# Conditioned attention on one core: the last seven units' order of work written out anew

**Profiler page.** The page is one execution under the profiler, slowest core; times in us unless marked ns, Lnnn a source line. Parts: engine busy times, 40 slices in busy tenths (PEclk is TensorE's granted clock), DMA queues, the critical chain, the costliest instruction groups (busy, mean ns, idle before and its releaser), DMA issues.

```text
span 158.0 us, 4112 instructions
## 1 busy us (share of the span) xinstructions
PE 151.8 (96%) x1050; PEld 139.3 (88%) x1050; DVE 134.1 (85%) x331; ACT 109.9 (70%) x353; POOL 126.1 (80%) x241
## 2 busy tenths in 40 slices
PE   7998899999999999999999999999999999998992
PEld 7954579889999999999999999999999999988891
DVE  1599978998888889888888888998888888978882
ACT  3248998988888888988888888898866654442210
POOL 7579798599999999998999999999999987872000
PEclk9999999999999999999999999999999999999999
DMA  5976111223233323333233332222211221222112
GB/s 162 293 240 182 19 23 19 50 50 87 76 79 82 86 51 85 82 83 86 53 82 83 83 82 80 52 49 50 52 44 24 50 50 46 51 51 54 42 37 100
DMA packets 28309, 12.04 MB, mean 76 GB/s; under 512 B 19008, under 2 KB 28160, under 8 KB 28288
## 3 DMA queue, kind: packets, MB, share of 16 engines
q1 hardware_dynamic: 27712, 11.21, 27.6%
q10 hardware_dynamic: 576, 0.59, 1.3%
HBM read 5.56 MB, written 4.19 MB: 62 GB/s over the span
## 4 chain that ended last, share of the span: by engine, by line
PE 84%; DVE 4%; POOL 3%; DMA 3%; issue 2%; ACT 1%; ACTq 1%; DVEq 0%; POOLq 0%
PE s_ps L882 17%; PE y_ps L960 17%; PE o_ps L945 15%; PE pt_ps L929 9%; PE qkv_even_ps L918 8%; PE qkv_odd_ps L918 8%; PE xt_ps L894 4%; DMA x_sb<-x 3%; PE qkv_odd_ps L909 3%; PE qkv_even_ps L909 2%; POOL k_rope_sb L359 1%; POOL h_sb L330 1%; DVE diff_sb L470 1%; DVE bn_sb L515 1%; PE xt_ps L945 1%
## 5 line engine op out<-in xcount | busy, mean ns | idle before, releaser
L370 POOL TENSOR_TENSOR q_rope_sb<-qk_sb,const_in_sb 128x512 f32<-128x512 f32 x29 | 37.3, 1285 | 0.0
L784 ACT ACTIVATE prob_t_sb<-pt_ps 128x512 f32<-128x512 f32 (+1 forms) x32 | 18.9, 592 | 21.6 <-PE pt_ps L929 21.6
L882 PE MATMUL s_ps<-k_bd_sb,q_t_sb 128*128 128x128 f32 x252 | 33.5, 276 | 0.1
L960 PE MATMUL y_ps<-v_bd_sb,prob_t_sb 128*128 128x68 f32 x252 | 32.1, 270 | 0.2 <-ACT prob_t_sb L784 0.2
L882 PEld LDWEIGHTS s_ps<-k_bd_sb,q_t_sb 128*128 128x128 f32 x252 | 30.7, 192 | 1.1 <-DVE q_t_sb L454 0.7
L960 PEld LDWEIGHTS y_ps<-v_bd_sb,prob_t_sb 128*128 128x128 f32 x252 | 30.9, 192 | 0.8 <-ACT prob_t_sb L784 0.4
L945 PE MATMUL o_ps<-w_o_sb,y_t_sb 128*128 128x256 f32 x120 | 30.9, 380 | 0.0
L945 PEld LDWEIGHTS o_ps<-w_o_sb,y_t_sb 128*128 128x128 f32 x120 | 21.9, 189 | 1.9
L470 DVE TENSOR_TENSOR diff_sb<-s_ps,max_sb 128x512 f32<-128x512 f32 (+1 forms) x32 | 21.7, 678 | 0.9
L463 DVE TENSOR_REDUCE max_sb<-s_ps 128x16 f32<-128x512 f32 (+1 forms) x32 | 20.8, 650 | 1.9 <-PE s_ps L882 1.7
L454 DVE STREAM_TRANSPOSE q_t_sb<-q_rope_sb 128x512 f32<-128x512 f32 x32 | 22.4, 699 | 0.0
(11 more groups left out here) (83 smaller groups left out, 263.2 us busy)
## 6 DMA issues: line engine op xcount, KB each, us to landing
out<-x_sb SPq DMA_DIRECT2D x32, 128.0 KB, 1.7
x_sb<-x SPq DMA_DIRECT2D x30, 128.0 KB, 2.1
k_bd_sb<-k_t_sb SPq DMA_DIRECT2D x124, 16.0 KB, 1.8
x_sb<-x ACTq DMA_DIRECT2D x2, 128.0 KB, 3.7
w_qkv_sb<-w_q_t SPq DMA_DIRECT2D x1, 256.0 KB, 4.5
w_o_sb<-w_o_t SPq DMA_DIRECT2D x1, 256.0 KB, 2.9
ada_sb<-ada_t SPq DMA_DIRECT2D x1, 192.0 KB, 3.0
ada_sb<-ada_t ACTq DMA_DIRECT2D x1, 192.0 KB, 3.2
```

Of the source, the lines that this page charges most:

```text
L370: pool.tensor_tensor(q_rope_sb[:, p].rearrange("p r s c -> p s r c"), qk_sb[:, p, 0:DQ].rearrange("p (r c) -> p r c", c=HD).unsqueeze(1).b ...
L784: act.activation(prob_t_sb[:, p].rearrange("p g q -> p (g q)")[:, cols], pt_bank(half)[:, cols], ACT.Exp, scale=SCALE).then_inc(exp_done, 1)
L882: last = pe.matmul(s_bank(half)[:, g * P:(g + 1) * P], q_t_sb[:, p, g * J:(g + 1) * J].rearrange("p j t -> p (j t)"), k_bd_sb[:, p, g].rea ...
L960: last = pe.matmul(y_blocks(half)[:, g // 2, g % 2], prob_t_sb[:, u % 2, g], v_bd_sb[:, u % V_BUFFERS, g], start=True, stop=True)
```

**Starting point.**

- time, median of 3 (lowest to highest): 160.28 us (159.64 to 160.43)
- profiled execution, its span: 159.74 us, 158.0 us
- TensorE busy over the span: 151.8 us (96%)
- VectorE, ScalarE, GpSimd busy: 134.1, 109.9, 126.1 us
- granted clock of TensorE: 1.00 throughout
- TensorE busy in 128-133, 133-138 us: 5.00, 5.00 of 5.00 us
- TensorE busy in 138-143, 143-148, 148-153 us: 4.70, 4.54, 4.76 of 5.00 us
- VectorE busy in the same three: 3.47, 4.47, 4.42 us
- VectorE idle before the reciprocal of unit 27, at 139.25 us: 1.05 us, ended by the heads product

**Reference program.**

```python
proj = t_emb @ W_ada.T + b_ada
scale, shift = (proj[:, :C], proj[:, C:])
h = (x - mu) * jax.lax.rsqrt(var + LN_EPS)
h = h * (1.0 + scale[:, None, :]) + shift[:, None, :]
q = (h @ Wq.T)                      # 16 heads
c_kv = h @ Wkd.T
k, v = c_kv @ Wku.T, c_kv @ Wvu.T   # 4 heads each
q = q * cos + _rotate_half(q) * sin
k = k * cos + _rotate_half(k) * sin
scores = jnp.einsum('bhtd,bhsd->bhts', q, k_exp) / jnp.sqrt(HEAD_DIM)
attn = jax.nn.softmax(scores, axis=-1)
y = jnp.einsum('bhts,bhsd->bhtd', attn, v_exp)
out = y.transpose(0, 2, 1, 3).reshape(B, T, C) @ Wo.T
return x + out
```

**Modification.** The loop of steps now ends before step 25 instead of step 28, and the work of steps 25 to 27 and of the end is written out for GpSimd, VectorE, ScalarE and TensorE in a new order. The operations, their tiles and their semaphores are the same; the list of the DMA queue is untouched. In the old order a step has on TensorE: scores(i), heads_out(i-1), qkv(i+3), project(i-2), diff_t(i), xhat_t(i+5); on VectorE: residual(i-3), q_turn(i+1), row_max(i), subtract_max(i), k_turn(i+2), inverse(i-1), divide(i-1), y_turn(i-1), mod(i+5).

```diff
@@ -46,7 +46,7 @@
 PLAIN = 8
 FIRST_STEP = 4
 
-TAIL = 28
+TAIL = 25
 WARM = 8
 
 
@@ -409,6 +409,18 @@
             shift(7)
             k_rope(6)
             steps(step)
+            shift(29)
+            q_rope(27)
+            h_low(29)
+            k_rope(28)
+            q_rope(28)
+            shift(30)
+            k_rope(29)
+            h_low(30)
+            shift(31)
+            q_rope(29)
+            k_rope(30)
+            h_low(31)
             q_rope(30)
             k_rope(31)
             q_rope(31)
@@ -626,35 +638,61 @@
             y_turn(2)
             mod(8)
             steps(step)
+            residual(22)
+            q_turn(26)
+            row_max(25)
+            subtract_max(25)
+            k_turn(27)
+            q_turn(27)
+            inverse(24)
+            mod(30)
+            residual(23)
+            divide(24)
+            row_max(26)
+            subtract_max(26)
+            k_turn(28)
+            y_turn(24)
+            inverse(25)
+            mod(31)
+            divide(25)
+            q_turn(28)
+            residual(24)
+            row_max(27)
+            k_turn(29)
+            subtract_max(27)
+            y_turn(25)
+            inverse(26)
+            row_max(28)
+            subtract_max(28)
+            residual(25)
+            divide(26)
             q_turn(29)
-            residual(25)
-            inverse(27)
-            row_max(28)
             k_turn(30)
             q_turn(30)
-            subtract_max(28)
+            inverse(27)
+            y_turn(26)
             divide(27)
             y_turn(27)
+            row_max(29)
             residual(26)
-            row_max(29)
             k_turn(31)
-            q_turn(31)
             subtract_max(29)
             inverse(28)
-            residual(27)
             divide(28)
             y_turn(28)
+            residual(27)
             row_max(30)
             subtract_max(30)
+            q_turn(31)
             inverse(29)
+            residual(28)
             divide(29)
-            residual(28)
             row_max(31, 0)
+            subtract_max(31, 0)
             y_turn(29)
             row_max(31, 1)
-            subtract_max(31, 0)
+            inverse(30)
             subtract_max(31, 1)
-            inverse(30)
             divide(30)
             y_turn(30)
             residual(29)
@@ -834,10 +872,23 @@
             norm(9)
             v_blocks(6)
             steps(step)
+            h_high(29)
+            qk_out(28)
+            exps(25)
+            v_blocks(28)
+            qk_out(29)
+            norm(31)
+            v_blocks(29)
+            exps(26)
+            h_high(30)
+            h_high(31)
+            qk_out(30)
+            exps(27)
             qk_out(31)
-            v_blocks(31)
+            v_blocks(30)
             exps(28)
             exps(29)
+            v_blocks(31)
             exps(30)
             exps(31, 0)
             exps(31, 1)
@@ -1009,25 +1060,42 @@
             xhat_t(8)
             diff_t(3)
             steps(step)
+            scores(25)
+            xhat_t(30)
+            qkv(28)
+            heads_out(24)
+            diff_t(25)
+            project(23)
+            scores(26)
+            qkv(29)
+            heads_out(25)
+            diff_t(26)
+            xhat_t(31)
+            project(24)
+            scores(27)
+            heads_out(26)
+            qkv(30)
             scores(28)
+            diff_t(27)
+            project(25)
+            qkv(31)
             heads_out(27)
-            qkv(31)
-            project(26)
             diff_t(28)
             scores(29)
+            project(26)
+            heads_out(28)
             project(27)
-            heads_out(28)
+            scores(30)
             diff_t(29)
-            scores(30)
+            project(28)
             heads_out(29)
-            project(28)
+            diff_t(30)
             scores(31, 0)
-            diff_t(30)
             scores(31, 1)
             heads_out(30)
             diff_t(31, 0)
+            project(29)
             diff_t(31, 1)
-            project(29)
             heads_out(31, 0)
             heads_out(31, 1)
             project(30)
```

**Outcome.** Faster: a run takes 0.73% less time than it did.

The changed kernel took 158.82 us (median of 16 runs, 158.27 to 161.34), the kernel before 160.16 us beside it (16 runs, 159.36 to 160.53). The ratio is 0.9927, 95% interval 0.9905 to 0.9950: faster by 0.7%, or 1.2 us by the ratio and 1.3 us by the medians. The profiled execution took 158.71 us, its span is 156.9 us. The run of 161.34 us was a slow one, over 1.5% above the fastest, and the ratio leaves it out.

What follows compares the result with a forecast made beforehand. TensorE was taken to bound the kernel; of at most 2.0 us in its tail, 1.2 us at two transposes were to come back: 160.3 less 1.2 is 159.1 us, range 158.2 to 160.5.

Steps and rivals of the forecast that it cites:

- The sum: From unit 28's scores to TensorE's end: 15.8 us of work in 17.8 us, so 2.0 us to be had at most.
- The two waits named: On TensorE, transposes of units 28 and 29 came 0.30 and 0.47 us late, then took 0.66 us instead of 0.44.
- the 1.2 us of the forecast: Time lost at the transposes of units 28 and 29, about 1.2 us, expected to come back.
- The reason given for the first wait: Unit 28's transpose, 0.30 us late: blamed on VectorE's 1.05 us before unit 27's reciprocal, with unit 28's maximum queued behind.
- The second wait: Unit 29's transpose, 0.47 us late: output projections standing between scores and transpose were to cover it.
- the other 0.8 us: Last unit's chain from scores to output, with little left to run beside it: 0.8 us, not expected back.
- The way to the other side: VectorE, in program order, waits for output projections: two stops of about 1 us would give 161.3 us; chance of slower 0.12.
- The feared stop: On VectorE, unit 26's residual, ahead of unit 29's subtraction, waits for an output projection: a stop of about 1 us.

**Why the prediction was right, and where its reasons were not.**

**The main cause.** The gain is 1.40 us in the tail: the stretch from the scores of unit 25 to TensorE's last product went from 30.65 to 29.25 us. About 1.2 us of it came back at the transposes of units 28 and 29, and what had held these was VectorE's order: the turn of a later unit's queries stood between the maximum and the subtraction that the transpose needs. With the turns of the queries of units 30 and 31 put behind the subtractions of units 28 and 29, and nothing else moved, both waits were gone; the kernel took 159.30 us, a ratio of 0.9943 (0.9918 to 0.9968), and the stretch 30.04 us. With the reciprocal of unit 27 put behind the subtraction of unit 28 as well, and TensorE's list untouched, the stretch took 29.79 us and the time was 0.9955 (0.9929 to 0.9981) of before. In both of these traces 0.23 us are one late group of scores, unit 28's, which began before any of the moved operations and took its usual 0.89 us in other runs with the same lists up to there.

**The size was right.** Forecast were 159.1 us; measured were 158.82. The sum set TensorE's own groups, at the pace of the regular steps, against the time they took: 15.8 us of work in 17.8 us, so 2.0 us at most. The two waits named, 0.30 and 0.47 us before the transposes of units 28 and 29 with 0.66 instead of 0.44 us behind each, are gone: both transposes run in 0.44 us with no idle time before them, and these are the 1.2 us of the forecast. The rest was not forecast, and its terms nearly cancel: about 0.2 us from the last unit and 0.17 us from the split projections, less 0.16 us at the heads product of unit 27 (1.00 instead of 0.84 us). The forecast held that only time in which TensorE does less than its usual pace can be won. The split projections are an exception: in the new order three of the last four stand ahead of a heads product instead of behind one, and these took 1.04 to 1.06 us instead of 1.10. Why is not shown.

**The reason given for the first wait was not enough.** The forecast blamed the reciprocal of unit 27, before which VectorE was idle 1.05 us. With that reciprocal alone moved behind the subtraction of unit 28, the kernel took 160.29 us, a ratio of 1.0002: no gain. A second gate stood behind the first. The turn of the queries of unit 30 was queued between maximum and subtraction, and with the reciprocal out of the way it waited 0.82 us for GpSimd's rotation. In the trace of before the turn showed no wait, since the reciprocal had already used that time up: the rotation ended at 140.04 us, the turn started at 140.19. GpSimd's and VectorE's timeline of before:

```profile
138.75 1.29 POOL L370 TENSOR_TENSOR q_rope_sb<-qk_sb,const_in_sb 128x512 f32<-128x512 f32 x1
...
140.19 0.67 DVE L454 STREAM_TRANSPOSE q_t_sb<-q_rope_sb 128x512 f32<-128x512 f32 x1
```

The Trainium skill says in "PSUM — Partial Sum Buffer", section "Engine vs sequencer instructions", that VectorE's queue is strictly first in, first out. The trace with the reciprocal moved agrees: the maximum had ended by 140.00 us, and the subtraction, which needs only it and the scores, stood behind the waiting turn until 141.67. The two turns moved alone made the kernel faster (159.30 us), but VectorE still lost 1.22 us before the reciprocal, and an output projection then waited 0.20 us for the residual. So turns and reciprocal are two gates. The turns are the larger: opening them alone is worth about 0.8 us of the stretch (30.65 to 30.04 us, and the 0.23 us of the late group of scores on top). The reciprocal is worth 0.25 us, and only once the turns are moved; two pairs of traces show this (30.04 to 29.79, and 29.89 to 29.64 with the transpose of unit 30 moved in both), and the times are too coarse to confirm it.

**The second wait had no cause in the forecast.** The forecast counted on TensorE's new order, with output projections between the scores and the transpose, to cover it. That order was not needed: with VectorE's two turns moved alone the 0.47 us wait is gone. What stood in the way was the turn of the queries of unit 31, about 0.6 us of VectorE's work between the maximum and the subtraction of unit 29. (The two turns were only moved together, so that each held its own transpose is read from the order of the list.)

**The last unit was not quite as fixed as said.** The forecast left the other 0.8 us to the last unit's chain. About 0.5 of them lay one unit earlier in the kernel before: the heads product of unit 30 waited 0.24 us for its exponential and then took 1.11 us instead of 0.84, as TensorE's timeline and the chain show.

```profile
150.17 1.11 PE L960 MATMUL y_ps<-v_bd_sb,prob_t_sb 128*128 128x68 f32 x8 [0.24 <-ACT prob_t_sb L784]
```

```profile
150.17 1.11 PE y_ps L960 x8
```

In the changed kernel that product takes 0.90 us with no wait, but the two halves of unit 31's heads product take 0.47 and 0.66 us instead of 0.39 and 0.45, so about 0.2 us remain. The order of the last unit has a part in it: put back as it was in the changed kernel, the stretch grew from 29.25 to 29.47 us, with a 0.16 us wait before the first transpose of unit 31. The transpose of unit 30 moved ahead of the scores of unit 31 alone took the wait for the exponential away and gave nothing (160.12 us, ratio 0.9995): VectorE became the one waited for at once.

**The way to the other side did not open.** The feared stop, VectorE waiting for an output projection ahead of the subtraction of unit 29, is there but lasts 0.17 us in the changed kernel, and no transpose waits for it:

```profile
142.85 0.42 DVE L512 TENSOR_TENSOR x_sb<-o_ps,x_sb 128x256 f32<-128x256 f32 x1 [0.17 <-PE o_ps L996]
```

**Most of the diff was not needed for most of the gain.** With the two turns, the reciprocal, the transpose of unit 30 and the last unit's order moved, and steps 25 to 27 left as they were, the kernel took 0.9912 (0.9886 to 0.9939) of the time of before, and the stretch 29.50 us. The whole rewriting has 0.9927 and 29.25 us. What is left for the rest, the new lists of ScalarE and GpSimd among it, is 0.25 us by the trace and nothing that the times can tell.

**What to carry to other kernels.**

When a saturated engine stops, sum its own groups over the tail at the pace of its steady state: here that gave 2.0 us as the most to be had, and 1.40 came. For the cause, walk the whole list of the engine waited for between the operation that could start and the one that is needed, and look up when each one's inputs were ready, also of those that show no wait. An earlier stop can hide a later one in the trace, and then moving the earlier one alone gains nothing. Put the work that feeds later units behind the operation that the bottleneck waits for next.

**What the runs showed of the hardware.**

- In these traces TensorE's group behind a wait took longer than its usual time, too. In the kernel before, the transposes of units 28 and 29 took 0.66 instead of 0.44 us in the chain behind waits of 0.30 and 0.47 us. With the two turns, the reciprocal and the transpose of unit 30 moved, the two halves of unit 31's transpose waited 0.16 us and then took 0.44 and 0.33 us; without the wait, in the changed kernel, they take 0.22 each. In the first case the weight load started with the product, at 150.28 us, after 0.30 us of waiting for VectorE's subtraction; in the second it started at 149.66, 0.10 us ahead of the product.

- Weight loads sometimes stop with nothing to wait for that the profile shows. In the two traces with a late group of scores (the turns moved alone, and turns and reciprocal moved) the weight loads of unit 28's scores did so, and the group took 1.12 instead of 0.89 us in the chain; in the changed kernel it was the heads product of unit 27 (1.00 instead of 0.84 us). The timeline of TensorE's weight loads with turns and reciprocal moved:

```profile
137.70 0.97 PEld L882 LDWEIGHTS s_ps<-k_bd_sb,q_t_sb 128*128 128x128 f32 x8 [0.20 <-issue]
```

The cause is open. Such a stop sets how finely single traces of this kernel can be compared, about 0.2 us; the parts of 0.14 to 0.25 us named above are of that size and rest on one trace each, the reciprocal's on two pairs.
